# Attention and feed-forward block on eight cores: last store on ScalarE's queue, and another order of TensorE's last products

## The diff under test

Four edits:

1. The store of the last tile is issued from ScalarE's queue, behind ScalarE's last `hidden_high`; SyncE issues the other three and still waits for all four.
2. Chunks 0 and 1 of batch 0's down product go ahead of the second norm's transposes of batch 1.
3. DOWN_LAG is 4 in place of 3, so that gates 2, 3 and 4 of batch 1 follow one another, and the first down chunk of batch 1 comes behind gate 4.
4. The last two down chunks of batch 1 are run tile by tile: both chunks for tile 0, then both for tile 1.

```diff
-DOWN_LAG = 3
+DOWN_LAG = 4
...
+        def store(queue, tile):
+
+            b, t = divmod(tile, NT)
+            rows = out[N * b:N * (b + 1), :].rearrange("(p t) d -> p t d", t=NT)
+            queue.wait_ge(y_done, tile + 1)
+            queue.dma_start(rows[:, t, :], x1[:, tile, :]).then_inc(stored, 16)
+
...
-            for b in range(NB):
-                rows = out[N * b:N * (b + 1), :].rearrange("(p t) d -> p t d", t=NT)
-                for t in range(NT):
-                    tile = NT * b + t
-                    sp.wait_ge(y_done, tile + 1)
-                    sp.dma_start(rows[:, t, :], x1[:, tile, :]).then_inc(stored, 16)
+            for tile in range(TILES - 1):
+                store(sp, tile)
             sp.wait_ge(stored, 16 * TILES)
...
             hidden_high(1, FT - 1)
+            store(act, TILES - 1)
...
+                down(0, range(NT), range(2), split)
                 for t in range(NT):
                     transpose_second(1, t)
-                down(0, range(NT), range(FT - 2), split)
+                down(0, range(NT), range(2, FT - 2), split)
                 gate_up(1, 0, split)
                 gate_up(1, 1, split)
                 down(0, range(NT), (FT - 2, FT - 1), split)
-                for f in range(2, FT + DOWN_LAG):
-                    if f < FT:
-                        gate_up(1, f, split)
+                for f in range(2, FT):
+                    gate_up(1, f, split)
                     if f >= DOWN_LAG:
                         down(1, range(NT), (f - DOWN_LAG,), split)
+                down(1, range(NT), range(FT - DOWN_LAG, FT - 2), split)
+                for t in range(NT):
+                    down(1, (t,), (FT - 2, FT - 1), split)
```

## The computation

```python
x = x + _L0_xattn_ref(_layernorm(x), ctx_768, Wq, Wk, Wv, Wo, bo)      # 16 heads of 16, keys/values from ctx
x = x + _L0_ffn_ref(_layernorm(x), w_gate, w_up, w_down)

def _L0_ffn_ref(x, w_gate, w_up, w_down):          # x (16, 256, 256), hidden 768, weights int/127
    gate = jnp.einsum('bsd,hd->bsh', x, wg)
    up = jnp.einsum('bsd,hd->bsh', x, wu)
    h = jax.nn.silu(gate) * up
    return jnp.einsum('bsh,dh->bsd', h, wd)
```

## Baseline

| | us |
|---|---|
| median of 3 runs | 77.0 |
| lowest, highest | 76.85, 77.38 |
| the profiled execution | 77.05 |
| its span on the slowest core (core 6) | 74.9 |
| TensorE matmul busy | 66.4 (89%) |
| VectorE busy | 50.9 (68%) |
| ScalarE busy | 40.6 (54%) |
| GpSimd busy | 28.4 (38%) |

### One profiled run, no edit

The page is one execution under the profiler, slowest core; times in us unless marked ns, Lnnn a source line. Parts: engine busy times, 40 slices in busy tenths (PEclk is TensorE's granted clock), DMA queues, the critical chain, the costliest instruction groups (busy, mean ns, idle before and its releaser), DMA issues.

```text
span 74.9 us, 1571 instructions; the slowest of 8 cores (73.3 to 74.9 us)
## 1 busy us (share of the span) xinstructions
PE 66.4 (89%) x587; PEld 43.6 (58%) x587; DVE 50.9 (68%) x115; ACT 40.6 (54%) x80; POOL 28.4 (38%) x39
## 2 busy tenths in 40 slices
PE   1999699999997899999988999999999899999700
PEld 1998468564463343434544565549888488888200
DVE  4525619569679978989899999454587942685710
ACT  0530062551637988788687989494653653456200
POOL 5945300300400009999999962100094460000000
PEclk9999999999999999999999999999999999999996
DMA  0989942533658900899000000000000000040022
GB/s 0 244 178 255 321 158 66 151 98 105 210 33 110 272 13 0 121 181 130 1 0 4 0 0 9 0 0 0 9 0 0 0 0 0 0 140 9 0 76 73
DMA packets 5944, 5.56 MB, mean 74 GB/s; under 512 B 560, under 2 KB 5168, under 8 KB 5936
## 3 DMA queue, kind: packets, MB, share of 16 engines
q1 hardware_dynamic: 3744, 3.41, 14.8%
q0 software_dynamic: 1328, 1.18, 11.8%
q10 hardware_dynamic: 864, 0.85, 4.6%
HBM read 4.52 MB, written 0.52 MB: 67 GB/s over the span
## 4 chain that ended last, share of the span: by engine, by line
PE 57%; DVE 20%; DMA 6%; ACT 4%; issue 3%; POOL 2%; ACTq 2%; DVEq 1%
PE banks L925 10%; PE banks L854 10%; DVE neg_max L426 9%; PE banks L775 8%; DMA x<-in_x 6%; PE banks L939 6%; PE banks L895 5%; PE banks L789 3%; DVE xn L380 3%; PE banks L720 3%; PE banks L755 2%; POOL rstd L278 2%; PE banks L709 2%; PE banks L792 2%; ACTq L214 2%
## 5 line engine op out<-in xcount | busy, mean ns | idle before, releaser
L426 DVE TENSOR_REDUCE neg_max<-banks 128x2 f16<-128x512 f32 x32 | 20.6, 690 | 3.1 <-PE banks L775 3.0
L607 ACT ACTIVATE probs<-banks 128x1024 f32<-128x1024 f32 x16 | 16.2, 1019 | 0.5 <-PE banks L810 0.5
L775 PE MATMUL banks<-k_stack,q_stack 64*128 64x256 f16 x64 | 10.9, 274 | 1.3 <-DVE neg_max L426 0.6
L810 PE MATMUL banks<-q_aug,k_stack 64*128 64x256 f16 x64 | 10.3, 274 | 0.0
L925 PE MATMUL banks<-xt_l,w 128*128 128x256 f16 x48 | 9.2, 273 | 0.1
L925 PE MATMUL banks<-xt_h,w 128*128 128x256 f16 x48 | 9.2, 273 | 0.1
L601 ACT ACTIVATE q_aug<-banks 128x256 f16<-128x256 f32 x16 | 6.1, 383 | 5.5 <-PE banks L792 5.3
L775 PEld LDWEIGHTS banks<-k_stack,q_stack 64*128 64x128 f16 x64 | 3.6, 94 | 9.1 <-DVE neg_max L426 7.5
L854 PE MATMUL banks<-probs,v_pad 128*32 128x256 f32 x128 | 8.9, 386 | 0.0
L632 ACT ACTIVATE probs<-banks 128x256 f32<-128x256 f32 x12 | 4.6, 383 | 6.6 <-PE banks L925 5.6
L492 DVE SCALAR_TENSOR_TENSOR probs<-banks,probs 128x256 f32<-128x256 f32 x12 | 5.0, 420 | 4.4 <-ACT probs L632 4.4
(11 more groups left out here) (83 smaller groups left out, 107.7 us busy)
## 6 DMA issues: line engine op xcount, KB each, us to landing
x<-in_x SPq DMA_DIRECT2D x2, 256.0 KB, 5.6
out<-x SPq DMA_DIRECT2D x4, 128.0 KB, 2.3
w<-in_wg POOLq DMA_DIRECT2D x1, 384.0 KB, 7.5
w<-in_wu POOLq DMA_DIRECT2D x1, 384.0 KB, 5.4
w<-in_wd POOLq DMA_DIRECT2D x1, 384.0 KB, 7.6
ctx_f<-in_ctx_t ACTq DMA_DIRECT2D x2, 128.0 KB, 5.8
wq_f<-in_wq SPq DMA_DIRECT2D x1, 256.0 KB, 6.1
wv_f<-in_wv SPq DMA_DIRECT2D x1, 256.0 KB, 7.8
```

What stands on the lines that cost most here:

```text
L426: nc.vector.tensor_reduce(neg_max[s % NEG_MAXES][:, :, HALF * e], bank(MAX_BANK[e]).rearrange("q (h k) -> q h k", h=NT), AXX, ALU.max, neg ...
L607: nc.scalar.activation(probs[b][:, p].rearrange("k e j q -> k e (j q)"), banks[:, first:first + 2, :], ACT.Exp).then_inc(pair_exp, 1)
L775: last = nc.tensor.matmul(bank(MAX_BANK[e])[:, N * h:N * (h + 1)], q_stack[b][half(e), column(b, p), P * h:P * (h + 1)], k_stack[b][half(e ...
L810: last = nc.tensor.matmul(bank(SCORE_BANK[s % 2] + e)[:, N * k:N * (k + 1)], k_stack[b][half(e), column(b, p), P * k:P * (k + 1)], q_aug[s ...
```

## Forecast, written ahead of the run

Bound: core 6's last-ending chain, through TensorE's gates, then the last adds and store. Gains 0.69 + 0.44 - 0.10 move the last add from 71.48 to 70.45; plus 3.3 and 2.15 gives 75.9 us, range 75.1 to 76.5.

## Measured

New time over old: 0.983, so faster.

| | before | changed |
|---|---|---|
| median, us | 77.03 | 75.77 |
| lowest to highest, us | 76.85 to 77.38 | 75.68 to 75.81 |
| profiled execution, us | 77.05 | 75.68 |
| its span on the slowest core, us | 74.9 (core 6) | 73.6 (core 6) |

The medians are of four executions each. The ratio of changed to before is 0.983, with a 95% interval of 0.980 to 0.986: faster by 1.7%, 1.26 us between the medians. Forecast were 75.9 us and a range of 75.1 to 76.5.

The account below looks back on a forecast made before the run.

Parts of the forecast that it names:

- Two down chunks ahead: At batch 1's second norm: eight down matmuls before the transposes fill TensorE's waiting; 0.69 us gained, bounds 0.59 and 0.69.
- gate 0's wait for the low half: Batch 1's first gate, after the transposes: no wait expected, bound 0.1 us; a wait over 0.1 was a sign of error.
- The slack of 0.05: At batch 1's first gate: the second norm's low half ready at 60.90, wanted at 60.95.
- Lag of four: Batch 1's gates: one down chunk, four matmuls, leaves the way to gate 5; 0.44 us gained, bounds 0 and 0.44.
- the rival in which the engines behind the gates fall behind: Three successive gates of batch 1: VectorE can't keep up, the 0.44 is lost; 76.35 us, chance 0.12.
- Tile by tile: Last two down chunks of batch 1: tile 1's add waits behind four more matmuls; 0.10 us lost, bounds 0.1 and 0.
- The last store: From the last add to the span's end: 3.3 us, from core 4's landing of 2.9; bounds 2.2 and 6.2.
- the two causes of the hole: Between the last two stores: SyncE's queue stuck behind its first store, or a shared DMA engine busy with an instruction packet.
- The free-queue rival: Last stores: the hole was the queue's own, both land at normal pace; 74.8 us, up to 75.5, chance 0.18.
- the cold queue: Last store: ScalarE's queue, last used at 13 us, lands it in 5.8; 78.8 us, chance 0.03.
- the 0.1 that edit 1 was to bring: Last store on ScalarE's queue: freeing the issue alone gains 0.1 us, as core 4's landing of 2.9 suggests.
- Reference point: Whole execution: span of 73.75 plus the 2.15 around it, taken from the 77.05 execution, gives 75.9 us.

Follow-up runs that it names:

- u3: Changed kernel with the second norm's transposes again ahead of all down chunks of batch 0; 76.54 us, ratio 0.992.
- u4: Changed kernel with DOWN_LAG back at 3; 76.25 us, ratio 0.988.
- u2: Changed kernel with the last two down chunks of batch 1 run for both tiles side by side again; 75.99 us, ratio 0.983.
- f1: Changed kernel with TensorE waiting for the first three stores to land before the jump that ends its branch; 74.81 us, ratio 0.973.
- f3: Kernel before the change with only TensorE's late jump added, all four stores on SyncE's queue; 75.94 us, ratio 0.986.
- f4: Changed kernel with TensorE's branch, flag load and second path taken out; 74.66 us, ratio 0.971.
- u1: Changed kernel with all four stores issued by SyncE again; 76.05 us, ratio 0.985.

## Review

### Why the prediction came out as it did

Step by step, with the stretch from batch 1's normalisation to the last add as the ruler (13.29 before, 12.29 changed: 1.00 gained, 1.03 forecast). One more view of before is needed for the first step, the weight loads of the transposes of L878 in the earlier trace rows, from the timeline of core 6:

```profile
52.54 0.25 PEld L878 LDWEIGHTS banks<-ident,o_n 128*128 128x128 f32 x2
...
52.93 0.20 PEld L878 LDWEIGHTS banks<-ident,o_n 128*128 128x128 f32 x2
```

- *Two down chunks ahead.* 0.69 forecast, 0.68 measured (u3). The size is right but two terms of it are not. The four transposes took 0.44 and not 0.56. The row of L878 was read as one without waits, but its third weight load stood for 0.14 (52.79 to 52.93 in the rows above). So 0.12 more than the forecast said was idle time to be won. Against it, gate 0's wait for the low half, taken as nothing with a bound of 0.1, was 0.13 in the matmuls and 0.23 at the weight load: one of the signs of being wrong that the prediction had named did show. That the two errors cancel to 0.01 is luck. The slack of 0.05 that the prediction found there was worth nothing, since with faster transposes the gate came earlier and met the same low half.
- *Lag of four.* 0.44 forecast, 0.44 measured (u4). The gates ran at 0.87 apiece; the rival in which the engines behind the gates fall behind did not occur.
- *Tile by tile.* 0.10 lost up to the last add, as forecast (0.86 against 0.76). But the prediction let the loss run on to the end, and no run shows that it does: with the packet in place the side-by-side order (u2) had the earlier last add and a tail 0.23 longer on core 6 (0.26 on average), and the same ratio. The packet's end, not the last add, set the end of the span.
- *The last store.* 3.3 from the last add to the end forecast, 3.22 measured on core 6. Over the eight cores it is 2.68 to 3.24, so part of that agreement is luck. The choice between the two causes of the hole, by core 4's short issue and long landing, went the right way, and f1, f3 and f4 show what was then argued only. The free-queue rival (a landing of 1.8) did not occur, nor did the cold queue: ScalarE's store landed in 2.8 beside the packet and in 1.9 without it. Mis-sized is the 0.1 that edit 1 was to bring. It stands for the shorter landing of core 4; the profiles show 0.3 where the issue had been held up (2.15 against 1.85 behind the packet's end), and nothing where it had not been.
- *Reference point.* Span plus 2.15 gave 75.9; the execution profiled took 75.68 with a span of 73.61, 2.07 around it. That execution lies 0.22 below the forecast: 0.08 of it around the span, 0.08 in the tail, and 0.09 at the start, as the ruler itself began 0.09 earlier on core 6, less the 0.03 by which the stretch gained less than forecast. The median of the four lies 0.13 below the forecast.

The rule of the Trainium skill that the prediction weighed ("DMA: Bandwidth & Descriptors", section "Issuing engines are not separate DMA queues") holds in these runs: u1 and the changed kernel differ by 0.2% with overlapping intervals. By it alone the forecast was 76.0, also near. The sequencer time that the second queue saved was 0.75 to 1.44 us where SyncE's issue had been held, and 0.3 of that reached the end. In this kernel the DMA engines had a third customer, the instruction packet.

### What to carry to other kernels

When the last transfers land slower than the same transfers did earlier in the same kernel, look at what else the DMA engines carry in those two microseconds, instruction packets among them, before choosing another queue or tile order. An engine that is done early and ends in a jump can be held until all stores but the last have landed; that cost nothing here and gave 1.4% by itself (f3). And when a wait is moved, price the next wait from the same row as the one removed: here the low half was reckoned to be ready 0.05 before it was wanted, and it became the limit at once.

### What was not expected of the hardware

The last instruction packet, 16 KB, occupies a DMA engine for 0.91 to 1.50 us in the kernels where it meets the stores, and a store of 128 rows of 1 KB lands up to 1.3 us later beside it (3.1 against 1.8, u2, core 0), as eight of its rows come last, one by one. The sequencer that issues the next store on SyncE's queue can be held too, 1.12 to 1.81 us instead of 0.37 to 0.43; then the whole store is late and lands after up to 3.2. In two of the sixteen cores' profiles with the stores on SyncE's queue and the packet in place (before, core 4; u1, core 1) it was not held, and the landing was long nevertheless. Once the packet was out of the way (f3) it was held on none. The time of the packet tells the two cases apart: on the 14 held cores it starts at most 0.10 after the last issue begins, or before it; on the two others 0.25 and 0.49 after. Two cores are few, and no run moved the packet by such small steps, so that this decides it is not shown. ScalarE's queue was held on no core (0.37 everywhere), though the packet often started as early there (on core 0 of the changed kernel 0.07 ahead of the issue); why it is spared stays open.
